# Value product as three split passes, activations split a block ahead, values through memory

**Profile.** How to read it: one execution, slowest core, us unless ns; L and a number is a source line. 1 busy time by engine, 2 the same in 40 slices (tenths; PEclk the granted TensorE clock), 3 DMA queues, 4 the chain that set the end, 5 groups by cost and what they waited for, 6 DMA issues and landing times. The chain is left out here.

```text
span 3965.4 us, 46536 instructions
## 1 busy us (share of the span) xinstructions
PE 3764.5 (95%) x16630; PEld 2438.9 (62%) x16630; DVE 2077.9 (52%) x4371; ACT 1414.1 (36%) x2612; POOL 115.8 (3%) x114
## 2 busy tenths in 40 slices
PE   5799989999999999999999999979969999999998
PEld 2677765555555555555555555537758877778775
DVE  4444438766667667677676676614632232222222
ACT  0121112555555555555555555544421111111111
POOL 0000000000000000000000000000000000000000
PEclk8899987999999999999999999989989999999998
DMA  5233231222112121121212212036564343443432
GB/s 170 87 119 103 91 121 33 65 54 56 40 47 65 45 65 39 48 63 47 65 26 61 62 47 49 21 93 215 212 221 123 108 138 121 125 125 115 129 105 78
DMA packets 237542, 356.69 MB, mean 90 GB/s; under 512 B 117923, under 2 KB 128163, under 8 KB 223686
## 3 DMA queue, kind: packets, MB, share of 16 engines
q1 hardware_dynamic: 237118, 354.57, 30.1%
q10 hardware_dynamic: 264, 0.05, 0.0%
HBM read 243.50 MB, written 109.89 MB: 89 GB/s over the span
## 5 line engine op out<-in xcount | busy, mean ns | idle before, releaser
L1092 DVE TENSOR_REDUCE max_parts<-shared 128x1 f32<-128x512 f32 x2048 | 1246.6, 680 | 552.8 <-PE shared L964 552.8
L898 ACT ACTIVATE probs<-scoresT 128x512 f32<-128x512 f32 x2048 | 1056.4, 606 | 785.3 <-PE scoresT L944 772.4
L956 PE MATMUL av<-probs,v_stat 128*64 128x512 f32 x4096 | 935.1, 598 | 0.0
L944 PE MATMUL scoresT<-q_stack,k_stack 110*128 110x512 f32 x2048 | 839.8, 412 | 2.0 <-ACT probs L898 1.9
L964 PE MATMUL shared<-k_stack,q_stack 108*128 108x512 f32 x2048 | 796.5, 416 | 2.1 <-DVE basis_step L1080 1.9
L956 PEld LDWEIGHTS av<-probs,v_stat 128*64 128x64 f32 x4096 | 271.1, 136 | 494.1 <-issue 388.9
L944 PEld LDWEIGHTS scoresT<-q_stack,k_stack 110*128 110x128 f32 x2048 | 387.8, 190 | 283.1 <-issue 206.1
L964 PEld LDWEIGHTS shared<-k_stack,q_stack 108*128 108x128 f32 x2048 | 395.9, 193 | 149.2 <-DVE max_parts L1092 73.1
L1789 DVE CAST hid_hi<-hid 128x512 fp32r<-128x512 f32 x144 | 62.9, 437 | 713.5 <-ACT hid L1633 713.5
L1758 PE MATMUL acc<-hid_hi,w_ring 128*128 128x512 f32 x1296 | 417.0, 393 | 11.7 <-DMA w_ring<-w_lo_scratch 11.5
L1633 ACT ACTIVATE hid<-hid_ps,b_fc 128x512 f32<-128x512 f32 x144 | 99.2, 689 | 838.9 <-PE hid_ps L1691 838.9
(11 more groups left out here) (251 smaller groups left out, 2793.7 us busy)
## 6 DMA issues: line engine op xcount, KB each, us to landing
w_ring<-w_hi_scratch SPq DMA_DIRECT2D x144, 288.0 KB, 2.7
w_ring<-w_lo_scratch SPq DMA_DIRECT2D x144, 256.0 KB, 3.3
q_stack<-q_hi_scratch SPq DMA_DIRECT2D x64, 288.0 KB
k_stack<-k_hi_scratch SPq DMA_DIRECT2D x64, 288.0 KB
x_blk<-in_x SPq DMA_DIRECT2D x9, 1152.0 KB, 6.5
w_part<-in_L_cond_w_fc SPq DMA_DIRECT2D x32, 324.0 KB, 4.4
w_hi_scratch<-w_part_hi SPq DMA_DIRECT2D x32, 324.0 KB, 5.2
w_lo_scratch<-w_part_lo SPq DMA_DIRECT2D x32, 324.0 KB, 5.1
```

What stands on the lines that cost most here:

```text
L898: act.activation(pr[i % RING][:, x * 512:(x + 1) * 512], sc[(2 * i + x) % SCORES][:, :], ACT.Exp, scale=SCALE).then_inc(exp_done, 1)
L944: pe.matmul(sc[i % SCORES][:, :], k[u][0:STK + 2, m * P:(m + 1) * P], q[u][0:STK + 2, x * 512:(x + 1) * 512], start=True, stop=True).then_ ...
L956: last = pe.matmul(av[x * VW:(x + 1) * VW, :], vst[n % 2][:, m, :], pr[i % RING][:, x * 512:(x + 1) * 512], start=(m == 0), stop=(m == KT ...
L1092: dve.tensor_reduce(mxp[:, qt, kc:kc + 1], bk[:, :], op=ALU.max, axis=AX.X).then_inc(use_free, 1)
```

**Starting point.**

- median of 3 runs: 3971.8 us (3965.22 to 3975.33)
- the profiled execution: time, span: 3967.17 us, 3965.4 us
- granted TensorE clock, mean: 0.972
- TensorE busy (PE): 3764.5 us, 95% of the span
- VectorE busy (DVE): 2077.9 us, 52%
- ScalarE busy (ACT): 1414.1 us, 36%
- GpSimd busy (POOL): 115.8 us, 3%
- value products, line 572: 640 records, 158.5 us busy, 13.9 us idle before them

**Task.**

```python
def _ln(x):
    mu = jnp.mean(x, axis=-1, keepdims=True)
    var = jnp.mean(jnp.square(x - mu), axis=-1, keepdims=True)
    return (x - mu) * jax.lax.rsqrt(var + EPS)

def _attn(x, w_qkv, b_qkv, w_proj, b_proj):
    b, n, d = x.shape
    qkv = (x @ w_qkv + b_qkv).reshape(b, n, 3, H, HD)
    q, k, v = (qkv[:, :, i].transpose(0, 2, 1, 3) for i in range(3))
    scores = jnp.einsum('bhnd,bhmd->bhnm', q, k) * HD ** (-0.5)
    attn = jax.nn.softmax(scores, axis=-1)
    out = jnp.einsum('bhnm,bhmd->bhnd', attn, v)
    out = out.transpose(0, 2, 1, 3).reshape(b, n, d)
    return out @ w_proj + b_proj

x = x + gate_a * _attn(_ln(x) * (1 + scale_a) + shift_a, w_qkv, b_qkv, w_proj, b_proj)
h = _ln(x) * (1 + scale_f) + shift_f
x = x + gate_f * (gelu(h @ w_fc1 + b_fc1) @ w_fc2 + b_fc2)
# then z = x @ U, x = x + (z @ R - z) @ U.T, with U from qr(P), R = expm(skew(silu(cond) @ W.T + b))
```

**Modification.** The weights of all three products are split in setup into one pair of tiles, and the value product is made by the same three passes as queries and keys, with the roles of the operands exchanged: the token columns of the split activations are stationary, the split weights (288 columns) move. The split activations have two buffers, and VectorE splits the next block's chunks after groups 5, 6 and 7 of the current one; TensorE now waits for all of them before a block's values. The values go to a tile of two blocks, from there to memory, and attention loads them for each head by DMA; the tile of all values and the GpSimd copies are gone. The loop over blocks, a hardware loop before, is written out. In the MLP stage some small loads are issued earlier, the loads of the low half of its first weights follow one another by one semaphore, and the first product waits for less.

```diff
...
-        wh, wl, wv = g["wqk_hi"], g["wqk_lo"], g["wv"]
-        stage = sb("wqk_raw", [P, 2, 2 * D])
+        wh, wl = g["wqkv_hi"], g["wqkv_lo"]
+        stage = sb("wqkv_raw", [P, 2, 3 * D])
...
-                sp.dma_start(stage[0:rows(c), c % 2, :], io["L0_cond_w_qkv"][c * P:c * P + rows(c), 0:2 * D]).then_inc(stage_in[c % 2], 16)
+                sp.dma_start(stage[0:rows(c), c % 2, :], io["L0_cond_w_qkv"][c * P:c * P + rows(c), :]).then_inc(stage_in[c % 2], 16)
...
-            load_chunked(sp, wv[:, :, :], io["L0_cond_w_qkv"][:, 2 * D:3 * D], wv_in)
...
+    SPLIT_AFTER = {5: (0, 1), 6: (2, 3), 7: (4,)}
+    CHAINED = 1 + len(SPLIT_AFTER)
...
-        xh = sb("x_modT_hi", [P, KC, BLK], F32R)
-        xl = sb("x_modT_lo", [P, KC, BLK], F32R)
+        xh = sb("x_modT_hi", [P, 2, KC, BLK], F32R)
+        xl = sb("x_modT_lo", [P, 2, KC, BLK], F32R)
...
+        vo = sb("value_rows", [P, 2, TPB, D])
...
+                s.wait(sp, "v_ready", it * 2 * TPB + 2 * TPB)
+                sp.dma_start(vv[bass.ds(it, 1)].rearrange("a p t d -> p (a t) d"),
+                             vo[:, bass.ds(it % 2, 1), :, :].rearrange("p a t d -> p (a t) d")).then_inc(v_out["v_out"], 16)
...
-                    s.wait(act, "v_done", n * 2 * TPB)
...
-                s.wait(pe, "xm_ready", it * KC + KC)
+                s.wait(pe, "xs_ready", it * KC + KC)
+                u = it % 2
                 for t in range(TPB):
+                    toks = slice(t * P, (t + 1) * P)
                     for h in range(2):
 
                         s.wait(pe, "v_ready", it * 2 * TPB + max(0, 2 * t + h - 1))
-                        for c in range(KC):
-                            last = pe.matmul(vp[h][:, 0:HALF], xm[:, c, t * P:(t + 1) * P],
-                                             wv[:, c, h * HALF:(h + 1) * HALF], start=(c == 0), stop=(c == KC - 1))
+                        cols = slice(2 * D + h * HALF, 2 * D + (h + 1) * HALF)
+                        passes = split_passes(lambda c, k: wh[0:k, c, cols], lambda c, k: wl[0:k, c, cols],
+                                              lambda c, k: xh[0:k, u, c, toks], lambda c, k: xl[0:k, u, c, toks])
+                        for n, (w, xx) in enumerate(passes):
+                            last = pe.matmul(vp[h][:, 0:HALF], xx, w, start=(n == 0), stop=(n == len(passes) - 1))
                         last.then_inc(s["v_done"], 1)
-                s.wait(pe, "xs_ready", it * KC + KC)
                 for m in range(QKT):
 
                     s.wait(pe, "lo_ready", it * QKT + max(0, m - RING + 1))
                     cols = slice(m * P, (m + 1) * P)
                     passes = split_passes(lambda c, k: wh[0:k, c, cols], lambda c, k: wl[0:k, c, cols],
-                                          lambda c, k: xh[0:k, c, :], lambda c, k: xl[0:k, c, :])
+                                          lambda c, k: xh[0:k, u, c, :], lambda c, k: xl[0:k, u, c, :])
...
-            with pe.Fori(0, NBLK - 1) as it:
+            for it in range(NBLK - 1):
...
+            def split(n, j):
+
+                chunks = tuple(SPLIT_AFTER.values())[j]
+                if j == 0:
+                    s.wait(dve, "qk_done", (n - 1) * QKT if n else 0)
+                for c in chunks:
+                    s.wait(dve, "xm_ready", n * KC + c + 1)
+                    last = dve.tensor_copy(xh[:, n % 2, c, :], xm[:, c, :])
+                Chain(dve, s["chain"], n * CHAINED + 1 + j).do(last)
+                for c in chunks:
+                    r = rows(c)
+                    dve.tensor_tensor(xl[0:r, n % 2, c, :], xm[0:r, c, :], xh[0:r, n % 2, c, :].bitcast(F32), ALU.subtract
+                                      ).then_inc(s["xs_ready"], 1)
+
             def iteration(it, nxt):
 
-                s.wait(dve, "qk_done", it * QKT)
-                for c in range(KC):
-                    s.wait(dve, "xm_ready", it * KC + c + 1)
-                    last = dve.tensor_copy(xh[:, c, :], xm[:, c, :])
-                Chain(dve, s["chain"], it * 2 + 1).do(last)
-                for c in range(KC):
-                    r = rows(c)
-                    dve.tensor_tensor(xl[0:r, c, :], xm[0:r, c, :], xh[0:r, c, :].bitcast(F32), ALU.subtract).then_inc(s["xs_ready"], 1)
+                v_out.wait(dve, "v_out", it * 16 - 16)
                 for t in range(TPB):
                     for h in range(2):
                         s.wait(dve, "v_done", it * 2 * TPB + 2 * t + h + 1)
...
-                        dve.tensor_tensor(
-                            V[:, bass.ds((it // BPB) * H + h * (H // 2), H // 2), bass.ds((it % BPB) * TPB + t, 1), :].rearrange("p h a d -> p h (a d)"),
-                            vp[h][:, 0:HALF].rearrange("p (h d) -> p h d", d=HD),
-                            bvb[:, h, :].rearrange("p (h d) -> p h d", d=HD), ALU.add).then_inc(s["v_ready"], 1)
+                        dve.tensor_tensor(vo[:, bass.ds(it % 2, 1), t, h * HALF:(h + 1) * HALF].rearrange("p a d -> p (a d)"),
+                                          vp[h][:, 0:HALF], bvb[:, h, :], ALU.add).then_inc(s["v_ready"], 1)
...
+                    if nxt and m in SPLIT_AFTER:
+                        split(it + 1, tuple(SPLIT_AFTER).index(m))
...
+            for j in range(len(SPLIT_AFTER)):
+                split(0, j)
...
+            def load_values(n):
+                if n > 1:
+                    sp.wait_ge(av_done, (n - 1) * SLOTS)
+                rows_ = g["v_rows"][(n // H) * T:(n // H + 1) * T, (n % H) * HD:(n % H + 1) * HD]
+                sp.dma_start(vst[n % 2][:, :, 0:HD], rows_.rearrange("(t p) d -> p t d", p=P)).then_inc(v_in[n % 2], 16)
...
+                    if n + 1 < NH:
+                        load_values(n + 1)
...
-                    pool.tensor_copy(vst[(n + 1) % 2][:, :, 0:HD], V[:, n + 1, :, :]).then_inc(v_ready, 1)
...
-                        pe.wait_ge(v_ready, V_CLEARED + n + 1)
+                        pe.wait_ge(v_in[n % 2], 16 * (n // 2 + 1))
...
-                if k >= W1P:
-                    sp.wait_ge(w1_in[k % W1P], 16 * (k // W1P))
+                if k:
+                    sp.wait_ge(w1_in, 16 * k)
                 sp.dma_start(w1l[:, :, cols].bitcast(F32), g["w1_lo"][0:full * P, cols].rearrange("(c p) n -> p c n", p=P)
-                             ).then_inc(w1_in[k % W1P], 16)
+                             ).then_inc(w1_in, 16)
...
-            load_high(0)
-            load_low(0)
             sp.dma_start(URI[tail:P, :, full, :], URI[0:tail, :, full, :]).then_inc(s["b1_in"], 16)
             for r in (0, RD):
                 sp.dma_start(xo[r:r + RD, 0, :], UT[:, 0:D]).then_inc(s["b1_in"], 16)
+            load_high(0)
+            load_low(0)
...
-            s.wait(pe, "pads_ready", 2)
+            s.wait(pe, "pads_ready", 1)
...
```

More of the change, by code:

```diff
@@ L140, in setup @@
         w_in = [sem(f"W_in{k}") for k in range(WR)]
-        wa_used, w_used, qkv_hi, qkv_lo, wv_in, rows_ready = (
-            sem(x) for x in ("wa_used", "W_used", "qkv_hi", "qkv_lo", "wv_in", "ada_rows_ready"))
+        wa_used, w_used, qkv_hi, qkv_lo, rows_ready = (
+            sem(x) for x in ("wa_used", "W_used", "qkv_hi", "qkv_lo", "ada_rows_ready"))
         stage_in = [sem(f"wqk_in{c}") for c in range(2)]
@@ L194, in _ @@
                     load_qk(s)
-            sp.wait_ge(wv_in, 32)
         @block.gpsimd
@@ L209, in _ @@
             ch.do(pool.memset(X2[:, :, :], 0.0))
-            pool.memset(wv[rows(KC - 1):P, KC - 1, :], 0.0)
             pool.memset(zpad[:, :], 0.0).then_inc(mask_ready, 1)
@@ L418, in qkv @@
 def qkv(nc, io, g):
-    V = g["V"]
     MOD_AFTER = {4: (0, 1), 5: (2, 3), 6: (4,)}
+    SPLIT_AFTER = {5: (0, 1), 6: (2, 3), 7: (4,)}
+    CHAINED = 1 + len(SPLIT_AFTER)
     RING = 3
@@ L451, in qkv @@
         el = psum("elim_ps", [P, BLK])
-        names = ("bias_in ones_ready stack_in bvb_mm bvb_ready x_in x_used st_ready var_ready std_ready "
+        vo = sb("value_rows", [P, 2, TPB, D])
+        names = ("bias_in ones_ready stack_in bvb_mm bvb_ready x_in x_used var_ready std_ready "
                  "xn_ready tr_done xm_ready xs_ready qk_done hi_ready lo_ready v_done v_ready chain elim_chain row_ready elim_mm elim_ready")
@@ L457, in qkv @@
                       [f"out_{p}{i}" for p in ("hi", "lo") for i in rings], credit=16)
+        v_out = Counts(lambda n: sem("a_" + n), ["v_out"], ["v_out"], credit=32)
         w_qkv, b_qkv = io["L0_cond_w_qkv"], io["L0_cond_b_qkv"]
@@ L464, in _ @@
             outs.give(sp, *outs.sems)
+            v_out.give(sp, "v_out")
+            vv = g["v_rows"].rearrange("(k t p) d -> k p t d", p=P, t=TPB)
             sp.dma_start(bqk[:, :], b_qkv[0:2 * D].rearrange("(m p) -> p m", p=P)).then_inc(s["bias_in"], 16)
@@ L491, in iteration @@
                                      ).then_inc(s["x_in"], 16)
-            with sp.Fori(0, NBLK - 1) as it:
+            for it in range(NBLK - 1):
                 iteration(it, True)
@@ L496, in _ @@
```

(45 more changed lines are left out.)

**After the run.** Faster: a run takes 0.93% less time than it did.

The kernel took 3934.3 us (median of 4 runs, 3926.8 to 3937.7) against 3971.1 us before: ratio 0.9907, 95% interval 0.9891 to 0.9923, so 37 us or 0.9% faster. Timed again in three rounds it took 3926.2 us against 3967.1 us, ratio 0.9887 (0.9868 to 0.9907). The predicted 3942 us lies 8 us above the first median and 16 us above the second.

The account below looks back on a forecast made before the run. The prediction took TensorE to bound the query/key/value stage; -43 us (value phase) + 7 (elimination row) + 4 (first split) + 2 (setup) = -30 us gave 3942 us, between 3924 and 3964, with 0.80 for faster by over 0.3%.

Parts of the forecast that it names:

- main step: Value phase: 112 single-pass products replace 80 fp32 records, 15.7 us instead of 21.1 us with pause, -43 us over 8 blocks.
- The price of one product: Value phase: 0.234 us for 512 columns, scaled to 0.131 us for 288, taken as 0.14 us; 112 products take 15.7 us.
- The rival: Value phase: products start no closer than 0.19 us weight loads, phase 21.3 us, about 3988 us; slower by over 0.3%: 0.06.
- The old pause: Value phase: TensorE's 1.85 us pause for VectorE's split and emptying of value banks vanishes, within 5.4 us less a block.
- The elimination row: Query/key groups 5 to 7: splits ahead of the next elimination row charged 1 us in seven blocks, +7 us.
- the subtraction alone: Elimination row: slack of 2.05 us set against 1.9 us and a semaphore for splitting two chunks.
- the margin laid on top: Elimination row: 1 us charged in each of seven blocks despite the slack, +7 us.
- Setup and the first block: Wider weight staging in setup, +2 us without a row for it; first block waits for its split, +4 us.
- What was put at 0: Stores and loads of values, written-out loops, earlier small loads of the last stage: 0, transfers having ample time.

**Why the prediction was right, and which terms were off.**

The prediction was 3942 us, a gain of 30 us; the measured gain is 37 us and, in a second measurement, 41 us. Its main step held. Four of its terms were mis-sized, and that their errors cancelled in part was luck (see the sum below).

**Main cause.** The value product as three passes of fp32r is cheaper on TensorE than plain fp32. Before, 5 fp32 products leave 10 records a group that start 0.241 us apart, 19.3 us a block; after, 14 products a group start 0.133 us apart, 112 in 14.93 us, both at a granted clock of 1.00. With the value product alone put back to plain fp32 the kernel took 3964.8 us, 6 us less than the 3970.6 us of before timed beside it, where three passes gained 37 and 41 us. So 31 to 35 us of the gain are the product's form. In the profiles it is 4.55 us a block (53.70 us against 49.15 us): 4.26 us in the value phase, and most of the rest behind it, where the second query/key product started 0.45 us after the first with fp32 values and 0.24 us after it with fp32r values. The form alone would not have paid: with all three passes but the split moved back to the block's start the kernel took 3991.3 us, 21 us more than before.

The Trainium skill (FP8 and Floating Point Precision, "TensorE Precision Notes") says that true fp32 takes four passes through the array and that reduced-precision fp32 reads four bytes and truncates. For plain fp32 the trace agrees: an estimate of 5 products x 4 passes x 288 columns / 2.4 GHz is 2.4 us a group, and 19.3 / 8 = 2.4 us was measured. For fp32r one pass a product would be 14 x 288 / 2.4 GHz = 1.68 us, an estimate too; 14.93 / 8 = 1.87 us was measured, 11% more.

**The price of one product.** The prediction scaled 0.234 us for 512 columns to 0.131 us for 288 and took 0.14 us. Measured: 0.133 us. The rival, that no product can start closer than the 0.19 us of its weight load, is refuted: loads of 0.19 us overlap one another and start 0.13 us apart. This term was 0.7 us a block too careful, 6 us in all eight.

**The old pause.** The prediction read a pause of 1.85 us a block, in which TensorE waited for VectorE to finish its split and empty the value banks, and had it vanish. It did: idle time ahead of the value products went from 13.9 to 2.8 us. Phase and pause together were forecast at 5.4 us less a block; 6.38 us were measured, in seven blocks 44.7 us.

**The elimination row.** After a query/key group TensorE does a step of an elimination, whose row VectorE makes ahead of it. The prediction charged 1 us in each of seven blocks, because the splits now stand in front of that row, though its own rows gave a slack of 2.05 us against a cost of 1.9 us. Measured: 0.57 us a block, 4 us in all. The timeline after, with the split of two chunks ahead of the row:

```profile
331.45 1.29 DVE L656 TENSOR_TENSOR x_modT_lo<-x_modT,x_modT_hi 128x512 fp32r<-128x512 f32 x2
332.66 0.28 DVE L692 COPY basis_M<-elim_ps 64x128 f32<-64x128 f32 x1
332.97 0.15 DVE L676 RECIPROCAL pivot<-basis_M 1x1 f32<-1x1 f32 x1
333.16 0.24 DVE L677 TENSOR_SCALAR basis_step<-basis_M,pivot 1x63 f32<-1x63 f32 x1
333.46 0.49 PE L596 MATMUL elim_ps<-basis_M,basis_step 128*128 128x129 f32 x2
...
337.54 0.24 DVE L677 TENSOR_SCALAR basis_step<-basis_M,pivot 1x63 f32<-1x63 f32 x1
337.83 0.49 PE L596 MATMUL elim_ps<-basis_M,basis_step 128*128 128x129 f32 x2 [0.16 <-DVE basis_step L677]
```

The first row is ready at 333.40 and used at 333.46. After the next group TensorE waits, 0.16 us by the trace. The idle time shows only part of the loss: the last four elimination steps of a block lie 12.36 us apart from first to last (329.08 to 341.44 us), where it was 11.79 us before, and also 11.79 us with only the splits moved back to the block's start. The 0.57 us are the loss behind all three splits of a block. Two small savings hide it in the block's length. An old wait of 0.34 us ahead of a block's first elimination step is nearly gone (0.04 us); with only the loops written out it shrank too, and the block by 0.27 us. Another 0.2 us come from the form of the value product, as said above. So outside the value phase a block took 34.2 us before and after. Neither the subtraction alone (nothing) nor the margin laid on top (1 us) had the size.

**Setup and the first block.** Forecast: +2 us for the wider staging and +4 us because the first block waits for its split. In the profiled execution setup ended 12.5 us later and the first block's value product started another 2.3 us later. But two other kernels with the same setup program, one with the value product in fp32 again and one with the split at the block's start, ended it at 108.5 and 108.7 us, against 107.0 us before and 107.7 us in the kernel before with its loops written out: about 1 to 2 us for the wider staging. The kernel after, run again, ended it at 114.6 us. Most of the excess is TensorE's clock, at half for some squarings of the matrix exponential, which then followed one another after 3.05 us instead of 1.67 us: 7.1 us lost in nine steps in one execution, 4.6 us in the other. Both profiled executions of the full change had this loss and neither of the two other kernels did, whose setup is the same. So the wider staging alone does not bring it about every time; whether the full change does, or only makes it more frequent, stays open.

**What fills the sum.** Up to attention the profiles give +12.5 us (setup) + 2.3 (first split) - 2.8 (first value phase, 19.28 to 16.49 us, its first 3.4 us at half clock) - 44.7 (seven blocks) = -32.7 us, where -32.9 us was measured. Had setup ended 1.5 us later than before, as in the kernel with fp32 values, and not 12.5 us later, it would be -44 us.

The last stages add 3 us in this profile, so that its span is 29.9 us shorter. No effect of the change is shown there: from the first product after attention's output is read to the first of the MLP it took 275.1 us before, 277.5 us after, 277.9 us in the kernel before with only its loops written out, and 275.2 us in the changed kernel with fp32 values.

So the profiled gain of 29.9 us met the forecast of 30 us by luck. The eight blocks gained 47.5 us, where the forecast had 43 us less 7 us for the elimination row, so 36 us; setup and the first split took 14.8 us of it, where the forecast had 6 us, and the last stages 3 us, where it had nothing.

**What was put at 0.** The prediction gave no cost and no gain to the values' way through memory, the loops and the earlier small loads. Attention kept its length (2075.9 us from its first product before and after), and written-out loops alone measured 1.0005 of before. The reordered small loads of the MLP left TensorE's idle time ahead of its first product at 28.2 us, where it was 29.1 us; what ends it is now the load of the activations' low half instead of VectorE's split of a small matrix. Before and after:

```profile
L1691 PE MATMUL hid_ps<-mlp_x_hi,w_hi 128*128 (+1 forms) x720 | 280.9, 390 | 29.1 <-DVE UT_lo L1782 29.1
L1711 PE MATMUL hid_ps<-mlp_x_hi,w_hi 128*128 (+1 forms) x720 | 280.9, 390 | 28.2 <-DMA mlp_x_lo<-xs_lo_scratch 28.2
```

**What to carry to other kernels.**

Price a product by the distance between the starts of its records in a dense stretch, at its own type and number of columns: here three passes of fp32r beat plain fp32, 14 x 0.133 us against 10 x 0.241 us a group. Such a product needs its operands split before it can start, so here the split had to be made a block ahead: made at the block's start it turned a gain of 37 us into a loss of 21 us. Where a new step stands in front of a dependent one and takes nearly all of the slack that the rows show, expect a part of a microsecond and not nothing: here up to 1.9 us of work in 2.05 us of slack, three times a block, cost 0.57 us a block. Measure such a cost by the distance between the starts of the same work before and after, for the idle time showed 0.16 us of it.

**What the runs showed of the hardware.**

A long pause of TensorE cost more than its length here. With the split at the block's start, 6.58 us without a product were followed by 5.5 us at a granted clock of 0.50 (1.2 GHz), in which products of 288 columns started every 0.24 us instead of 0.133 us: 2.6 us more in each block. In the kernel before, a pause of 1.85 us left the clock at 1.00:

```profile
355.70:370.00 14.30, 14.30 (x59) 11.26 (x60) 4.76 (x12) 0.00 (x0) 0.00 (x0) 1.00 0.00 0
```

The Trainium skill (TensorE: Matmul & The Clock Gate, "HAM oscillation — how this bites in real kernels") describes the same pattern, waits between bursts of products that let the clock fall so that each burst starts cold; there the wait is for a DMA, here it is for VectorE. The trace of the kernel with the split at the block's start agrees, with 17.57 us instead of 14.93 us for the phase.

The same chain of small squarings in setup, 64 rows and columns each, ran mostly at 1.67 us a step in four of six profiled executions and partly at 3.05 us, at a granted clock of 0.50, in the two of the kernel after. Ahead of the squarings the clock was at 0.50 in the kernel before (70 to 86 us) as in the first profile of the kernel after (72 to 91 us). It then rose before the first squaring in the one and stayed low to 109 us in the other. In the second profile of the kernel after it rose in time, but fell inside the chain and without a long pause: TensorE was busy for 5.49 us of 6.00 us at a clock of 1.00, and for all of the next 10.2 us at 0.50. What decides between the two levels the runs do not show.
